# Regrouping gated rows in the store of the build instead of in the load of the last layer

**Profiler page.** The page is one execution under the profiler, slowest core; times in us unless marked ns, Lnnn a source line. Parts: engine busy times, 40 slices in busy tenths (PEclk is TensorE's granted clock), DMA queues, the critical chain, the costliest instruction groups (busy, mean ns, idle before and its releaser), DMA issues. The chain is left out here.

```text
span 1144.8 us, 33469 instructions
## 1 busy us (share of the span) xinstructions
PE 881.5 (77%) x14240; PEld 607.6 (53%) x14240; DVE 901.6 (79%) x1285; ACT 582.3 (51%) x1994; POOL 170.9 (15%) x316
## 2 busy tenths in 40 slices
PE   0794378888888888888888886499999897797555
PEld 0362344454455445444554453399999896453322
DVE  9977889999999999999999995666679657255454
ACT  0763566666566666665666562699992211100000
POOL 4807511112111211211112110000000000000000
PEclk9887789999899999998999998599999999598777
DMA  9922222222223222322232223970000199689994
GB/s 200 249 110 52 71 89 89 116 119 117 109 96 120 116 90 116 144 90 113 92 124 111 94 117 122 392 322 3 2 2 2 36 210 209 123 167 210 212 210 90
DMA packets 42345, 144.65 MB, mean 126 GB/s; under 512 B 13300, under 2 KB 13894, under 8 KB 41670
## 3 DMA queue, kind: packets, MB, share of 16 engines
q1 hardware_dynamic: 37014, 133.21, 39.2%
q0 software_dynamic: 2912, 7.92, 2.7%
q10 hardware_dynamic: 2256, 1.23, 0.5%
HBM read 78.63 MB, written 63.71 MB: 124 GB/s over the span
## 5 line engine op out<-in xcount | busy, mean ns | idle before, releaser
L1132 PE MATMUL b_ps<-b_mv,b_soh 64*128 64x50 bf16 (+1 forms) x9600 | 189.1, 189 | 110.0 <-DVE b_mv L1021 69.5
L1132 PEld LDWEIGHTS b_ps<-b_mv,b_soh 64*128 64x128 bf16 x9600 | 162.4, 95 | 160.3 <-DVE b_mv L1021 104.8
L1354 PE MATMUL layers_ps<-layers_u,layers_c 128*128 128x192 bf16 x2500 | 212.5, 248 | 12.4 <-ACT layers_u L1529 9.9
L1354 PEld LDWEIGHTS layers_ps<-layers_u,layers_c 128*128 128x128 bf16 x2500 | 209.3, 99 | 18.1 <-issue 8.7
L942 ACT ACTIVATE b_pos<-b_ps,k_coef 128x1024 f32<-128x1024 f32 x100 | 92.8, 928 | 131.2 <-PE b_ps L1132 131.2
L924 ACT ACTIVATE b_c_row<-b_ps 128x300 bf16<-128x300 f32 (+1 forms) x275 | 117.2, 426 | 81.2 <-PE b_ps L1132 76.2
L1021 DVE TENSOR_TENSOR b_mv<-b_mv,b_parts 128x2808 bf16<-128x2808 bf16 x100 | 148.2, 1482 | 0.0
L1059 DVE TENSOR_TENSOR b_y<-b_sim,b_ps 128x512 f32<-128x512 f32 (+1 forms) x175 | 110.1, 629 | 39.7 <-PE b_ps L1186 33.8
L1683 DVE STREAM_TRANSPOSE layers_c<-layers_c 128x3200 f32<-128x3200 f32 x25 | 87.4, 3505 | 63.9 <-DMA layers_c<-g_blocks 63.8
L1538 ACT ACTIVATE k_passed<-layers_c 128x128 bf16<-128x128 bf16 x450 | 131.4, 295 | 0.0
L1354 PE MATMUL layers_ps<-layers_c,layers_y 128*64 128x416 f32 (+1 forms) x400 | 92.9, 613 | 39.0 <-DVE layers_c L1683 39.0
(11 more groups left out here) (272 smaller groups left out, 1094.7 us busy)
## 6 DMA issues: line engine op xcount, KB each, us to landing
layers_c<-g_blocks SPq DMA_DIRECT2D x100, 400.0 KB, 22.8
c_blocks<-b_c_row SPq DMA_DIRECT2D x25, 800.0 KB, 3.3
layers_c<-c_blocks SPq DMA_DIRECT2D x12, 1600.0 KB, 26.7
g_blocks<-b_g_row SPq DMA_DIRECT2D x13, 832.0 KB, 3.6
g_blocks<-b_g_row SPq DMA_DIRECT2D x13, 768.0 KB, 3.4
g_blocks<-head_odd SPq DMA_DIRECT2D x12, 832.0 KB, 3.7
g_blocks<-head_odd SPq DMA_DIRECT2D x12, 768.0 KB, 3.3
prep_attr<-in_edge_attr SPq DMA_DIRECT2D x2, 1883.0 KB
```

Of the source, the lines that this page charges most:

```text
L1132: return nc.tensor.matmul(out, lhsT, rhs, start=start, stop=True, skip_group_check=True)
L1354: return nc.tensor.matmul(out_, lhsT, rhs, start=start, stop=True, skip_group_check=True)
```

**Timings so far.**

| | us |
|---|---|
| median of the runs | 1145.72 |
| the profiled execution | 1146.52 |
| its span | 1144.8 |
| VectorE busy in the span | 901.6 |
| TensorE busy in the span | 881.5 |
| VectorE waiting for `g_blocks` loads, all | 63.8 |
| DMA loads of `g_blocks` on the chain that ended last, share of the span | 10% |
| one block in the build: its two gated stores issued between | 450.31 and 457.40 |
| the next block's first evacuation into that block's parity | 465.21 |

**Task.**

```python
h = jnp.maximum(_layernorm(x, axis=-1), 0.0)
x = x + _L3_gnn_ref(h, edge_index, edge_attr_16, W_edge, b_edge, W_node, b_node)

def _L3_gnn_ref(x, edge_index, edge_feature, W_edge, b_edge, W_node, b_node):
    gate = sigmoid(edge_feature @ W_edge + b_edge)[:, 0]
    xp = x @ W_node.T + b_node
    row, col = edge_index[0], edge_index[1]
    summed = segment_sum(gate[:, None] * xp[col], row, num_segments=num_nodes)
    cnt = segment_sum(ones, row, num_segments=num_nodes)
    return summed / maximum(cnt, 1.0)[:, None]
```

**Patch.** The store of a gated block now writes it regrouped: four transfers, each from 32 partitions of the row buffer to all 128 rows of the block in DRAM, in pieces of 800 numbers. The load is one transfer of 128 whole rows of 3200 numbers. The semaphores' counts follow. The same regrouping is done in the path for further rounds of the build, which these inputs don't take.

```diff
             def add_out(r, b, par):
                 w = r * NB + b
-                done, gates = 32 * (w - NB) + 16, 51 * r + 2 * b - 45
+                done, gates = 80 * (w - NB) + 16, 51 * r + 2 * b - 45
...
-            def gated_out(b, h0, h1):
-                sp.dma_start(g_dram[b * P:b * P + P, h0 * P:h1 * P], g_row[b % 2][:, h0:h1, :].rearrange("p h d -> p (h d)")
-                             ).then_inc(s_stored[b % 2], 16)
+            def gated_out(b, i0, i1):
+                grouped = g_dram[b * P:b * P + P, :].rearrange("(j c) (s x) -> s c j x", c=SQ, s=4)
+                for i in range(i0, i1):
+                    sp.dma_start(grouped[i], g_row[b % 2][SQ * i:SQ * i + SQ, :, :].rearrange("c h d -> c (h d)").rearrange(
+                        "c (j x) -> c j x", j=4)).then_inc(s_stored[b % 2], 16)
...
                     sp.wait_ge(s["evac"], 3 * NL * b + 6 + 3 * 4)
-                    gated_out(b - 1, 0, 12)
+                    gated_out(b - 1, 0, 2)
                     sp.wait_ge(s["evac"], 3 * NL * b + 6 + 3 * 8)
-                    gated_out(b - 1, 12, NB)
+                    gated_out(b - 1, 2, 4)
                 counts_out(b)
...
-                    act.wait_ge(s_stored[par], 24 * b + (48 - 24 * par))
+                    act.wait_ge(s_stored[par], 40 * b + (80 - 40 * par))
...
-                for j in range(4):
-                    sp.dma_start(rows[b % RING][SQ * j:SQ * j + SQ, :].rearrange("c (s x) -> c s x", s=4),
-                                 g_dram[b * P:b * P + P, SQ * NB * j:SQ * NB * (j + 1)].rearrange("(s c) x -> c s x", s=4)
-                                 ).then_inc(s_row[b % RING], 16)
+                sp.dma_start(rows[b % RING], g_dram[b * P:b * P + P, :]).then_inc(s_row[b % RING], 16)
...
             def square_off(b):
-                dve.wait_ge(s_row[b % RING], 64 * (b // RING + 1))
+                dve.wait_ge(s_row[b % RING], 16 * (b // RING + 1))
```

More of the change, by code:

```diff
@@ L815, in add_out @@
                 gate(gates + 1)
[L816 to L819, removed]
+                grouped = g_dram[bass.ds(b * P, P), :].rearrange("(j c) (s x) -> s c j x", c=SQ, s=4)
+                for i in range(4):
+                    pool.dma_start(grouped[i], g_row[par][SQ * i:SQ * i + SQ, :, :].rearrange("c h d -> c (h d)").rearrange(
+                        "c (j x) -> c j x", j=4), accum_op=ALU.add, max_dma_last_dim=NP).then_inc(s["further"], 16)
+                pool.wait_ge(s["further"], done + 80)
             def first(r):
@@ L849, in widen @@
             def widen():
-                pool.wait_ge(s_stored[0], 48 * (NB // 2 + 2))
-                pool.wait_ge(s_stored[1], 48 * (NB // 2 + 1))
+                pool.wait_ge(s_stored[0], 80 * (NB // 2 + 2))
+                pool.wait_ge(s_stored[1], 80 * (NB // 2 + 1))
                 pool.dma_start(c_dram, c16_dram).then_inc(s["further"], 16)
@@ L869, in counts_out @@
                 sp.dma_start(c16_dram[b * P:b * P + P, :], c_row[b % 2][:, :, :].rearrange("p h d -> p (h d)")).then_inc(s_stored[b % 2], 16)
-            def gated_out(b, h0, h1):
-                sp.dma_start(g_dram[b * P:b * P + P, h0 * P:h1 * P], g_row[b % 2][:, h0:h1, :].rearrange("p h d -> p (h d)")
-                             ).then_inc(s_stored[b % 2], 16)
+            def gated_out(b, i0, i1):
[3 more added lines that the diff above has]
+                        "c (j x) -> c j x", j=4)).then_inc(s_stored[b % 2], 16)
             for par in range(2):
-                for i in range(3):
-                    sp.dma_start(prime_dram[3 * par + i], k["ones"][:, 0:4]).then_inc(s_stored[par], 16)
+                for i in range(5):
+                    sp.dma_start(prime_dram[5 * par + i], k["ones"][:, 0:4]).then_inc(s_stored[par], 16)
             sp.wait_ge(k["starts"], 32)
@@ L883, in _ @@
                     sp.wait_ge(s["evac"], 3 * NL * b + 6 + 3 * 4)
-                    gated_out(b - 1, 0, 12)
+                    gated_out(b - 1, 0, 2)
                     sp.wait_ge(s["evac"], 3 * NL * b + 6 + 3 * 8)
-                    gated_out(b - 1, 12, NB)
+                    gated_out(b - 1, 2, 4)
                 counts_out(b)
[L888 to L891, removed]
+            gated_out(NB - 1, 0, 2)
+            gated_out(NB - 1, 2, 4)
+            sp.wait_ge(s_stored[0], 80 * (NB // 2 + 2))
+            sp.wait_ge(s_stored[1], 80 * (NB // 2 + 1))
         @block.scalar
@@ L935, in begin @@
                 if again(r):
-                    act.wait_ge(s["further"], 32 * (w - NB) + 16)
+                    act.wait_ge(s["further"], 80 * (w - NB) + 16)
                 else:
-                    act.wait_ge(s_stored[par], 24 * b + (48 - 24 * par))
+                    act.wait_ge(s_stored[par], 40 * b + (80 - 40 * par))
             def positive(v, g):
@@ L1850, in four_layers @@
     g_dram = nc.dram_tensor("g_blocks", [NB * P, NP], F32).ap()
-    prime_dram = nc.dram_tensor("prime", [6, P, 4], F32).ap()
+    prime_dram = nc.dram_tensor("prime", [10, P, 4], F32).ap()
     full = [P, NB, F]
```

**Predicted.** Gated-row loads bound the kernel behind 1000 us. Transposes ending at 1078 instead of 1129.9 us save about 50 us, 15 us after them stays, and 5 us more may come back or go: 1091 us, range 1080 to 1112.

**After the run.** The edit saved 5.5% of the run time.

The kernel takes 1085.72 us after the change (median of four runs, 1077.83 to 1090.82) against 1147.44 us before it, measured beside it. The ratio is 0.9452, with a 95% interval of 0.9383 to 0.9522, so the change makes the kernel about 5.5% faster. The profiled execution took 1077.83 us, with a span of 1076.2 us, 68.6 us under the span before.

The account below looks back on a forecast made before the run.

Parts of the forecast that it names:

- loads bind the last layer: Last layer: gated-row loads at 212 GB/s set the pace, 7.77 us a block; after the change about 4 us.
- the pieces of 3,200 bytes: Gated-block loads: the change takes the regrouping, with its 3,200-byte pieces, off the path behind 1000 us.
- about 50 us go in the late part: Last layer: fifteen transposes left at 1026.92 us end at 1078 us instead of 1129.9 us, at 3.43 us each.
- What follows the last transpose: Kernel's end: 15 us stays, a last product of 5.46 us and the transposes back.
- the early transposes: Between 928 and 964 us: they wait for loads as well; that may give back 5 us more.
- the build holds its pace with the new stores: Build: DMA idle over half the time, so stores in small pieces from 32 partitions should not slow it.
- The room for the stores: Build: 7.8 us from last issue to next evacuation, against 4 us for the store's last half plus about 2 us start.
- stores from 32 partitions would cost 60 us: Build: stores at under half rate free buffers 2.5 us late in 24 blocks, giving 1150 us; chance of slower 0.05.
- a clock which falls between products: TensorE's clock falling between products, or loads nearer 4.5 us, may take as much as the 5 us given back.

Follow-up runs that it names:

- the last two experiments: Kernel before with the new stores alone, old loads: 1144.45 us; kernel before with loads from the seventh gated block held back: 1155.38 us.

**Why the prediction was right, and where it missed.**

The main cause is the number of partitions that one load spreads over. A load over 32 partitions runs at half of what DMA gives over 128, and before the change the loads of the gated blocks set the pace of the last layer. The change makes each of them one transfer over 128 partitions: 421 to 426 GB/s instead of 212, a block in 3.85 us instead of 7.77 us. Two kernels separate this from the length of the pieces. With the changed kernel's load cut into pieces of 3,200 bytes over all 128 partitions, the rate was 403 GB/s and the kernel took 1085.76 us, as long as the changed one (1084.3 us beside it). With whole rows loaded in four quarters of 32 partitions, the rate was 209 to 221 GB/s and the kernel took 1140.29 us, as long as the one before (1141.25 us beside it).

The Trainium skill, SBUF — State Buffer (Door 1: The DMA port swizzle), has a transfer over 32 partitions reach 8 of 16 ports and gives about 218 GB/s as the limit for it, and 436 GB/s for 128 partitions. The traces agree, with 209 to 221 and 421 to 426 GB/s.

Point by point, from the 1091 us forecast to the 1085.72 us measured:

- That loads bind the last layer and would take about 4 us a block: right, 3.85 us. The prediction took the rate from the count blocks' loads, 415 GB/s over 128 partitions. It spoke of the pieces of 3,200 bytes when it named what leaves the path; they were worth 5% of the rate, the partitions the rest. The change takes both off the load, so the forecast came out without having to tell them apart; in that it was lucky.
- That about 50 us go in the late part, where the transposes then follow each other at 3.43 us: right. Seven came at 3.42 us, the next ones at 3.85 us, as loads of 3.85 us and transposes of 3.5 us are close. From the first product to the end the profiles show 144.8 us before and 95.1 us after, 49.7 us less. What follows the last transpose was to stay at 15 us; it was 13.0 us.
- That the early transposes, those between 928 and 964 us, give back some 5 us more: too small, the profiles show 15.3 us from the first load to the first product. Of these, 9.9 us lie ahead of the last addition of layer three: VectorE had waited 15.0 us for loads in five early transposes, and layer three's additions, the mean and the variance, which stand behind them in its timeline, came late. The next 4.7 us are a pause of TensorE that the prediction had not seen in the trace.
- What that pause was: before, TensorE stood still for 7.48 us with no releaser named, as it left the conditional code of layer three, while DMA was full with gated loads. With the same slow loads held back, so that DMA was idle there, the unexplained part fell from 6.54 us to 0.92 us. With loads in quarters of the partitions, slow but without the old short pieces, TensorE stood still for 7.83 us again, 6.88 us of them unexplained. So, by one run of each, the pause needs loads in flight. That TensorE waits there for code that comes behind the loads fits: one packet of the queue called instruction moved inside the pause. Which engine it was for is not shown. The Trainium skill, Runtime: NRT & Kernel Launch (Instruction fetch mechanics), says that a taken branch out of the window at hand forces a fetch by DMA before execution goes on; the traces agree in so far as the pause stands at such a place and goes away with the traffic.
- That the build holds its pace with the new stores, since it reckoned 7.8 us from a block's last store to the next use of the buffer and 6 us for the store: this step failed, by a little. The stores alone, with the old loads, made the kernel slower by a ratio of 1.0045 (1.0011 to 1.008), 1144.45 us against 1139.57 us. The room for the stores was not what failed, though it was less than reckoned: ScalarE's work behind its wait for them starts at 463.50 us in the profile before, 6.1 us after the last one was issued, and the new ones land in 4.3 to 5.0 us at the median. The price stands, as far as the profiles show it, in something that the prediction had put at nothing, single blocks of the build that grow longer: with the new stores, 1 to 4 blocks of a profile take 22.75 to 23.32 us at full clock instead of 21.87 us, with the old ones none takes over 22.3 us. In the kernel with the new stores alone TensorE stands still for 4.2 us in all in four pauses. With the lower clock of other blocks set apart, an estimate leaves 2.0 to 5.5 us over in 22 blocks with the new stores and 0.4 to 0.7 us with the old ones. Why TensorE pauses there stays open. That stores from 32 partitions would cost 60 us, the way to slower that the prediction named, did not come. The new load with the old stores, the regrouping left out, gives the other side of the sum: 1077.35 us against 1141.25 us, so 63.9 us gained, and about 5 us of it are given back by the stores.
- That a clock which falls between products may take some: in the late stretch it hardly happened, since TensorE no longer waits long. The profile after shows a granted clock of 1.00 from 1030 to 1050 us, the one before 0.67 from 1050 to 1060 us.

By these sums the total came out 5 us below the forecast because the part ahead of the first product, underrated by 10 us, outweighed the 5 us that the stores cost. That the misses had opposite signs is luck, and the four runs of the changed kernel, 1077.83 to 1090.82 us, are too far apart to show a difference of 5 us by themselves.

**What to carry to other kernels.**

When a transfer that sets the pace spreads over a quarter of the partitions, look for a place with idle DMA where the same regrouping can be done, and let the hurried transfer be one of all 128 partitions; here it paid 64 us and cost about 5. Compare the GB/s of the stretch with that of another stretch whose DMA is equally full: 212 against 415 at a share of 1.0 told the gain ahead of time. A wait also delays what stands behind it in the same engine's timeline, as the additions behind the five early transposes here, so count the early waits and pauses without a releaser, not only the steady state.

**What was not expected of the hardware.**

Loads in flight lengthen the time in which TensorE leaves a conditional block: 6.54 us without a cause in the chain with them, 0.92 us without. Stores in small pieces come with something alike in the build, where no such block ends: pauses of TensorE of about 1 us with no releaser, 4.2 us in all in the kernel with the new stores alone, none in the kernel before.

Equal executions differ by more than 10 us: the kernel before took 1133.97 to 1149.74 us beside the last two experiments. A block of the build takes 21.9 us at a granted clock of 1.00 and mostly 23.4 to 23.5 us at a mean of 0.93, and 6 to 12 of 22 blocks had the lower mean, or a still lower one, in the profiles of these kernels. Single profiles of them can't be compared to better than that, unless the blocks at the lower clock are counted off first.
